# Norms of layers 1 to 3: ScalarE scales the first expert's rows, GpSimd adds to x, and VectorE takes the statistics one sequence later

## The chip, the cores and the metric

The kernel runs on one core of a Trainium2 chip. The metric is the device time in microseconds (us) of one execution; lower is better. Engines are called by the profile's short names: PE is TensorE (PEld its weight load), DVE is VectorE, ACT is ScalarE, POOL is GpSimd, SP is SyncE.

## The reference

The input is x, 8 sequences of 512 tokens of 128 channels, in fp32. Four layers follow, each with the same frame:

```
xn = _layernorm(x, axis=-1)
s = _Ln_attn_ref(xn, ...)            # a mixer: linear attention, a state space, T5 attention, ALiBi attention
g = _silu(_Ln_ffn_ref(xn, ...))      # a mixture of experts (layers 0 to 2) or a quantized FFN (layer 3)
x = x + s * g
```

`_layernorm` subtracts the mean over the 128 channels and divides by sqrt(variance + 1e-5). The frame's last line of one layer and the layernorm of the next are computed in one stage, and that stage is what the diff touches. The experts of layer 2 are chosen two for each token, so its g before the silu is the sum of two rows, each times its share:

```
w = jax.nn.softmax(top_v, axis=-1)[:, :, None]
out = (w * sel).sum(axis=1)
```

## The kernel before

x, s and g stay in SBUF as [128 partitions, 32 tiles, 128]. A tile is 128 tokens, a sequence is 4 tiles (TPS), and there are NB = 8 sequences. The program is a row of blocks, one stage each; a block ends when all engines have ended it, so the stages don't overlap.

`norm_block` stands at the head of each layer. Its loops run over the sequences b. For layers 1 to 3 (`combine`) it does this for each sequence:

- ACT takes silu of g into a buffer `gate`, a ring of 4 (L347).
- `scale(b)` on DVE: s = s * gate (L380), one 128x512 instruction with both inputs in SBUF.
- `add(b)` on DVE: x = x + s (L384), of the same size.
- `measure(b)` on DVE: four `bn_stats`, one for each tile (L392).
- `collect(b)` on DVE: four `bn_aggr` that make mean and variance of them (L398). It is issued one sequence late.

Only when all 8 sequences are collected does ACT take the root of all variances (L352). DVE then makes the reciprocal and one Newton step (L119 to L123) and normalizes tile by tile (L429), PE transposes (L129) and ACT copies the transposes out (L355). The root is thus a barrier inside the block.

The three blocks differ in where g comes from (`top`):

- L1norm (`top=0`): g lies in SBUF already.
- L2norm (`top=1`): SP gathers g from DRAM, without a ring. The block also builds a bias table for the next stage, in an object `Bias`: DVE lays it out first (L1546), POOL fills constants in `bias.make` (the last is the memset of L1573), SP writes and loads it, PE turns eight pieces, and ACT copies these out (L1609) ahead of its root.
- L3norm (`top=2`): SP gathers the rows of both experts into `rows`, a ring of 4 sequences (L286); from the fifth on it waits until `summed` says that the sequence four before was summed. `first_half(b)` on DVE multiplies the first expert's rows by their share (four `tensor_scalar` of 128x128, L365). `second_half(b)` on DVE adds the second expert's rows times their share (four `scalar_tensor_tensor`, L374), which have two inputs in SBUF.

Some instructions outside `norm_block` serve as prices. In layer 3's attention, ACT alternates Exp (L2205) with Identity (L2218, L2225) over all 8 sequences, and POOL subtracts one SBUF tensor from another (L2352). In layer 1's state-space stage POOL issues scattered transfers (L624) while DVE computes `ssm_y` from two SBUF tensors (L1451).

Every engine runs its instructions in the order in which they are written. The order on DVE in L3norm is first_half(b+1), scale(b), collect(b-1), add(b), second_half(b+1), measure(b). Two `@block.gpsimd` parts in one block run on POOL one after the other, in the order in which they stand in the source.

Of the kernel before, what the change touches and what calls it, by code (L numbers as in the profile page):

```python
# [19 lines left out]
ALU = mybir.AluOpType  # L20
ACT = mybir.ActivationFunctionType
# [4 lines left out]
TPS = SEQ // P  # L26
# [75 lines left out]
def cols(t, b):  # L102

    return t[:, bass.ds(b * SEQ, SEQ)]


def tiles(t, b):

    return t[:, bass.ds(b * TPS, TPS), :]
# [5 lines left out]
def inverse_root(nc, link, out, root, var, tmp):  # L115


    V = nc.vector
    link(V.reciprocal(out, root))  # L119
    link(V.scalar_tensor_tensor(tmp, var, EPS, out, ALU.add, ALU.mult))  # L120
    link(V.tensor_tensor(tmp, tmp, out, ALU.mult))
    link(V.tensor_scalar(tmp, tmp, -0.5, 1.5, ALU.mult, ALU.add))
    link(V.tensor_tensor(out, out, tmp, ALU.mult))  # L123
# [158 lines left out]
def gather(k, sp, b, top, dst):  # L282


    rows = k.answers[k.n_sorted * k.LAYER_ROWS - 2 * k.NT * P:k.n_sorted * k.LAYER_ROWS, :].rearrange("(t p j) d -> p t j d", p=P, j=2)
    sp.dma_start(dst, rows[:, b * TPS:(b + 1) * TPS, 0:top, :]).then_inc(k.got[b], 16)  # L286
    k.n_got[b] += 16


def norm_block(k, name, combine, router=None, logits=None, keep=None, top=0, stage=None, bias=None):  # L290
# [3 lines left out]
    nc, NB = k.nc, k.NB  # L294
    RING = 4
    HALF = NB // 2
    with ExitStack() as ctx:
        st = Stage(k, name, ctx)
        summed, half_sum = st.sem("summed"), st.sem("half_sum")
        gated, scaled, added, measured, collected = (st.sem(n) for n in ("gated", "scaled", "added", "measured", "collected"))  # L300
# [5 lines left out]
        rows = st.sb("rows", [P, RING, TPS, 2, P]) if top == 2 else None  # L306
# [3 lines left out]
        block = ctx.enter_context(nc.Block())  # L310
        arrived = [n + 16 for n in k.n_got]

        if top:
            @block.sync
            def _(sp):
                for b in range(NB):
                    if top == 2:
                        if b >= RING:
                            sp.wait_ge(summed, b - RING + 1)
                        gather(k, sp, b, 2, rows[:, b % RING])  # L320
                    else:
                        gather(k, sp, b, 1, tiles(k.g, b).unsqueeze(2))
                    if bias and b == 1:
                        bias.write(sp)
                if bias:
                    bias.load(sp)
                    bias.store_rows(sp)
# [6 lines left out]
        def xn(b, t):  # L334
            return keep[:, b * TPS + t, :] if keep is not None else xg[:, b % RING, t, :]

        @block.scalar
        def _(act):
            for b in range(NB):
                if combine:  # L340
                    if top == 2:
                        act.wait_ge(summed, b + 1)
                    elif top == 1:
                        act.wait_ge(k.got[b], arrived[b])
                    if b >= RING:
                        act.wait_ge(scaled, b - RING + 1)
                    nc.scalar.activation(gate[:, b % RING], tiles(k.g, b), ACT.Silu).then_inc(gated, 1)  # L347
            if bias:
                for n in range(bias.EARLY):
                    bias.move(act, n, flip_ps[n % 3])  # L350
            act.wait_ge(collected, NB)
            nc.scalar.activation(root[:], mv[:, :, 1], ACT.Sqrt, bias=k.eps[:]).then_inc(rooted, 1)  # L352
            for b in range(NB):
                act.wait_ge(turned, b + 1)
                nc.scalar.copy(cols(k.xnT, b), turn_ps[b % 4][:]).then_inc(moved, 1)  # L355
            if bias:
                bias.fill_rows(act)

        @block.vector
        def _(dve):  # L360
            def first_half(b):
                dve.wait_ge(k.got[b], arrived[b])
                for t in range(TPS):
                    tile = b * TPS + t
                    ins = nc.vector.tensor_scalar(k.g[:, tile, :], rows[:, b % RING, t, 0, :], k.share[:, 0, tile:tile + 1],  # L365
                                                  None, ALU.mult)
                ins.then_inc(half_sum, 1)

            def second_half(b):
                dve.wait_ge(half_sum, b + 1)  # L370
                for t in range(TPS):
                    tile = b * TPS + t
                    g = k.g[:, tile, :]
                    ins = nc.vector.scalar_tensor_tensor(g, rows[:, b % RING, t, 1, :], k.share[:, 1, tile:tile + 1], g,  # L374
                                                         ALU.mult, ALU.add)
                ins.then_inc(summed, 1)

            def scale(b):
                dve.wait_ge(gated, b + 1)
                nc.vector.tensor_tensor(tiles(k.s, b), tiles(k.s, b), gate[:, b % RING], ALU.mult).then_inc(scaled, 1)  # L380

            def add(b):
                dve.wait_ge(scaled, b + 1)
                nc.vector.tensor_tensor(tiles(k.x, b), tiles(k.x, b), tiles(k.s, b), ALU.add).then_inc(added, 1)  # L384

            def measure(b):
                if combine:
                    dve.wait_ge(added, b + 1)
                else:
                    dve.wait_ge(k.x_in[b], 16)  # L390
                for t in range(TPS):
                    ins = nc.vector.bn_stats(stat[:, b % RING, t, :], k.x[:, b * TPS + t, :])  # L392
                ins.then_inc(measured, 1)

            def collect(b):
                dve.wait_ge(measured, b + 1)
                for t in range(TPS):
                    ins = nc.vector.bn_aggr(mv[:, b * TPS + t, :], stat[:, b % RING, t, :])  # L398
                ins.then_inc(collected, 1)

            if bias:
                bias.lay_out(dve)
            if top == 2:
                first_half(0)
                second_half(0)
            for b in range(NB):
                if top == 2 and b + 1 < NB:
                    first_half(b + 1)
                if combine:
                    scale(b)  # L410
                if b >= 1:
                    collect(b - 1)
                if combine:
                    add(b)
                if top == 2 and b + 1 < NB:
                    second_half(b + 1)
                measure(b)
            collect(NB - 1)
            if bias:
                bias.sum_slopes(dve)  # L420
            dve.wait_ge(collected, NB)
            dve.wait_ge(rooted, 1)
            inverse_root(nc, Link(dve, chain), rstd[:], root[:], mv[:, :, 1], newton[:])
            for b in range(NB):
                if keep is None and b >= RING:
                    dve.wait_ge(turned, b - RING + 1)
                for t in range(TPS):
                    tile = b * TPS + t
                    ins = nc.vector.tensor_scalar(xn(b, t), k.x[:, tile, :], mv[:, tile, 0:1], rstd[:, tile:tile + 1],  # L429
                                                  ALU.subtract, ALU.mult)  # L430
                ins.then_inc(normed, 1)
            if E:
                dve.wait_ge(scored, 1)
                nc.vector.tensor_copy(logits[:].rearrange("p t e -> p (t e)"), logit_ps[:, 0:k.NT * E]).then_inc(read, 1)
# [905 lines left out]
def layer0(k, sb):  # L1340
# [8 lines left out]
    with ExitStack() as ctx:  # L1349
# [24 lines left out]
        def work(dve, link):  # L1374
# [4 lines left out]
            for j, dst in enumerate((gamma[:, 0:P], gamma[:, P:W], beta[:, 0:P], beta[:, P:W])):  # L1379
                link(V.tensor_copy(heads(dst), gb[:, j, :].unsqueeze(1).to_broadcast([P, HEADS, 8])))  # L1380

        setup_block(k, loads)
        norm_block(k, "L0norm", False, gate_w, k.logits, xn, stage=0)
        turn_block(k, "L0turn", 0, [(wT[:, 0:3 * P], [qkv_n[:, c, :] for c in range(3)]),
                                    (wT[:, 3 * P:5 * P], [p_n[:, c, :] for c in range(2)])], work)
# [583 lines left out]
def layer2(k, sb):  # L1969
# [5 lines left out]
    with ExitStack() as ctx:  # L1975
        table = Bias(k, ctx, w["rel_T"], skewed)
        norm_block(k, "L2norm", True, w["gate_wT"], k.logits, k.s, top=1, bias=table)
        route_block(k, "L2route", k.logits, w["gate_b"], 2, "pair", k.s_rows, 2, table)
# [477 lines left out]
```

## Time and profile before

| what | us |
|---|---|
| three runs: median (lowest to highest) | 2474.96 (2468.89 to 2475.29) |
| the profiled execution, its own time | 2463.91 |
| its span in the trace | 2462.2 |
| L1norm, from the first silu's table load to the last aggregate | 463.78 to 485.02 |
| L2norm, from its first instructions to the last aggregate | 677.83 to 701.19 |
| L3norm, from the first gather's issue to the last aggregate | 1903.08 to 1941.68 |

The span is what the trace covers; the execution's own time is 1.7 us longer. All times of day below are from the span's start. In a row of the timeline an engine's instructions of one kind are merged, and the duration is from the first one's start to the last one's end. Such rows overlap a little on one engine, since an instruction's start can lie before the end of the one ahead of it; the distance between two starts is the pitch.

### The profile page before, as it was taken

How to read it: one execution, taken by the hardware profiler on the slowest of the kernel's cores; microseconds unless marked ns; L12 is line 12 of the kernel's file. 1: busy time of each engine (PE TensorE's matmuls, PEld its weight loads, DVE VectorE, ACT ScalarE, POOL GpSimd, SP SyncE). 2: the span in 40 equal slices, each digit the busy share in tenths (PEclk: the TensorE clock that was granted, in tenths of full speed). 3: DMA queues.
4: the chain of work that ended last, by engine and by line, in shares of the span. 5: the costliest groups of instructions: out<-in, count | busy, mean ns of one | idle time of the engine just before them, and what ended most of it. 6: DMA issues, size and time to landing. Idle time of an engine off the chain costs nothing. (4 is left out here: it accounts for less than half of the span.)

```text
span 2462.2 us, 41326 instructions
## 1 busy us (share of the span) xinstructions
PE 2040.5 (83%) x14039; PEld 1319.4 (54%) x14039; DVE 1458.4 (59%) x4086; ACT 1179.5 (48%) x2380; POOL 443.8 (18%) x522
## 2 busy tenths in 40 slices
PE   3435998468759999999999999999796188989978
PEld 3223996347744555555555555555596034444447
DVE  4675223642166777777777777777464766666615
ACT  1122553234436666666666666666232205555563
POOL 0154551044410111111110000000065100000000
PEclk9866998768959999999999999999898558898899
DMA  3412662045460000000000000001175322322101
GB/s 128 130 41 92 230 228 81 9 136 179 153 172 20 10 10 10 10 10 10 10 6 1 1 1 1 1 1 53 61 254 175 102 71 83 104 66 76 51 4 35
DMA packets 120234, 173.06 MB, mean 70 GB/s; under 512 B 16136, under 2 KB 79344, under 8 KB 119584
## 3 DMA queue, kind: packets, MB, share of 16 engines
q1 hardware_dynamic: 108016, 141.38, 18.2%
q0 software_dynamic: 11584, 23.91, 2.8%
q10 hardware_dynamic: 432, 5.19, 0.5%
q8 instruction: 113, 1.85, 0.3%
q14 instruction: 89, 0.73, 0.1%
HBM read 68.27 MB, written 45.40 MB: 46 GB/s over the span
## 5 line engine op out<-in xcount | busy, mean ns | idle before, releaser
L1797 ACT ACTIVATE t_p<-t_p,t_low 128x512 f32<-128x512 f32 x512 | 369.3, 721 | 333.4 <-DVE t_low L1868 333.3
L1868 DVE CUSTOM_DVE_ANT_0 t_p<-bank,L_skewed 128x512 f32<-128x512 f32 x512 | 332.6, 687 | 276.8 <-PE bank L1690 276.8
L129 PE MATMUL pair<-ident,t_p 128*128 128x128 f32 x2048 | 279.9, 280 | 0.0
L129 PEld LDWEIGHTS pair<-ident,t_p 128*128 128x128 f32 x2048 | 219.0, 141 | 94.8 <-issue 92.6
L2205 ACT ACTIVATE alibi_p<-pair 128x1024 f32<-128x1024 f32 (+1 forms) x192 | 169.0, 884 | 164.6 <-PE pair L2092 164.4
L2264 DVE CUSTOM_DVE_ANT_0 alibi_junk<-bank,alibi_later 128x512 bf16<-128x512 f32 (+1 forms) x256 | 150.8, 623 | 95.2 <-PE bank L2104 92.8
L1947 POOL COPY t_wide<-t_inverse 128x512 f32<-128x512 f32 x64 | 39.1, 611 | 892.2 <-DVE t_inverse L1884 883.4
L2104 PE MATMUL bank<-alibi_k_aug,alibi_q_aug 32*128 32x512 f32 (+1 forms) x256 | 105.3, 559 | 36.7 <-DMA alibi_k_aug<-aug_k 16.8
L1690 PEld LDWEIGHTS bank<-t_k_hi,t_q_hi 64*128 64x128 f32 x512 | 47.7, 183 | 161.6 <-issue 149.6
L1690 PE MATMUL bank<-t_k_hi,t_q_hi 64*128 64x512 f32 x512 | 127.8, 496 | 3.5 <-DVE t_low L1868 3.2
L1712 PE MATMUL pair<-t_pT,t_v 128*64 128x512 f32 x512 | 123.8, 605 | 1.6 <-DVE t_hT L1891 1.6
L1712 PE MATMUL pair<-g,t_v 128*64 128x512 f32 x512 | 124.0, 605 | 0.0
L2151 PE MATMUL bank<-alibi_p,alibi_v_aug 128*32 128x512 f32 (+3 forms) x1024 | 100.2, 490 | 15.6 <-ACT g L2211 15.6
L1690 PE MATMUL bank<-t_k_lo,t_q_hi 64*128 64x512 f32 x512 | 101.7, 394 | 0.0
L1690 PE MATMUL bank<-t_k_hi,t_q_lo 64*128 64x512 f32 x512 | 100.8, 390 | 0.0
L1797 ACT ACTIVATION_READ_ACCUMULATOR t_p<-t_p,t_low 128x1 f32 x512 | 96.3, 188 | 0.0
L2080 PE MATMUL pair<-alibi_q_aug,alibi_k_aug 32*128 32x384 f32 (+3 forms) x512 | 95.6, 412 | 0.3 <-ACT alibi_p L2205 0.2
L742 PEld LDWEIGHTS pair<-L0moe_w,L0moe_hT 128*128 128x128 f32 x624 | 91.9, 193 | 6.3
L742 PE MATMUL pair<-L0moe_w,L0moe_hT 128*128 128x128 f32 x624 | 95.2, 276 | 0.0
L703 POOL DMA_INDIRECT answers<-L0moe_y,L0moe_at x78 | 75.5, 967 | 81.9 <-DVE L0moe_at L803 68.3
L1877 DVE COPY t_pT<-pair 128x512 f32<-128x512 f32 x128 | 87.8, 686 | 1.6 <-PE pair L129 1.6
L2080 PEld LDWEIGHTS pair<-alibi_q_aug,alibi_k_aug 32*128 32x128 f32 x512 | 49.2, 201 | 72.6 <-issue 37.3
(488 smaller groups left out, 4401.6 us busy)
## 6 DMA issues: line engine op xcount, KB each, us to landing
L0moe_w<-L_packed SPq DMA_DIRECT2D x39, 578.0 KB, 3.4
L2moe_w<-L_skewed SPq DMA_DIRECT2D x39, 450.0 KB, 3.1
L1moe_w<-L_packed SPq DMA_DIRECT2D x23, 578.0 KB, 3.4
alibi_q_aug<-aug_q SPq DMA_DIRECT2D x8, 1024.0 KB, 7.6
alibi_k_aug<-aug_k SPq DMA_DIRECT2D x8, 1024.0 KB, 8.1
L_skewed<-bias_table SPq DMA_DIRECT2D x16, 448.0 KB, 10.3
slots<-g ACTq DMA_DIRECT2D x3, 1690.0 KB, 11.9
L0moe_xs<-slots SPq DMA_DIRECT2D x39, 130.0 KB, 3.2
```

Source lines behind the costliest of these rows:

```text
L129: last = nc.tensor.transpose(out[0:piece.shape[1], j * P:j * P + piece.shape[0]], piece, ident[0:piece.shape[0], 0:piece.shape[0]])
L742: ins = nc.tensor.matmul(down_ps[i % 2][:, h * P:(h + 1) * P], hT[:, n % (2 * chunks), h * P:(h + 1) * P], w[:, i % DEEP, at:at + P], star ...
L1690: ins = nc.tensor.matmul(score_ps[h][:], left[rows[h], n % 2, tile], right[rows[h], n % 2, :], start=(j == 0), stop=(j == 2))
L1712: ins = nc.tensor.matmul(mix_ps[rows[h], :], v[:, n % 2, j, rows[h]], pT[n % 2][:, h, j, :], start=(j == 0), stop=(j == TPS - 1))
L1797: nc.scalar.activation(p[:, u % RING, :], p[:, u % RING, :], ACT.Exp, bias=low[:, u % 16:u % 16 + 1], scale=-1.0, accum_out=sums[:, n % 2, ...
L1868: nc.vector.tensor_tensor_reduce(out=p[:, u % RING, :], in0=score_ps[h][:], in1=skewed[:, (n % PAIRS) * 2 + h, start:start + SEQ], scale=- ...
L1877: nc.vector.tensor_copy(pT[n % 2][:, 0, :, t * P:(t + 1) * P], turn_ps[0][:].rearrange("p (j n) -> p j n", n=P)).then_inc(moved[0], 1)
L2080: nc.tensor.matmul(flip_ps[u % 2][:, r % 2, a:e], k_aug[rows(r), n % AUG, G, c * P:(c + 1) * P], q_aug[rows(r), n % AUG, G, c * P:SEQ], st ...
L2104: nc.tensor.matmul(bank[:, 0:w], q_aug[rows(r), b % AUG, G, t * P:w], k_aug[rows(r), b % AUG, G, 0:w], start=True, stop=True).then_inc(sco ...
L2151: ins = nc.tensor.matmul(mix_ps[rows(r), c * P:SEQ], v_aug[:, n % 2, c, 4 * G + r, :], p[:, slot, r % 2, a:e], start=(c == 0), stop=True, ...
L2205: nc.scalar.activation(p[:, u % P_RING, :, 0:w], flip_ps[u % 2][:, :, 0:w], ACT.Exp).then_inc(expd, 1)
L2264: nc.vector.tensor_tensor_reduce(out=junk[:, s % 2, 0:w], in0=score_ps[s % 2][:, 0:w], in1=later[:, SEQ - w:SEQ], scale=1.0, scalar=-HUGE, ...
```

## The change

It alters `norm_block` for layers 1 to 3; layer 0 keeps its order. ACT gets `first_half`, as an activation with function Identity and the share as its scale, one sequence ahead of the silu. POOL gets `add`. In L2norm that part stands behind `bias.make` on POOL. DVE keeps `second_half`, `scale`, `measure` and `collect`; `measure` comes one sequence later than before and `collect` two.

```diff
+        if combine:
+            @block.gpsimd
+            def _(pool):
+                for b in range(NB):
+                    pool.wait_ge(scaled, b + 1)
+                    nc.gpsimd.tensor_tensor(tiles(k.x, b), tiles(k.x, b), tiles(k.s, b), ALU.add).then_inc(added, 1)
+
         @block.scalar
         def _(act):
+            def first_half(b):
+                act.wait_ge(k.got[b], arrived[b])
+                for t in range(TPS):
+                    tile = b * TPS + t
+                    ins = nc.scalar.activation(k.g[:, tile, :], rows[:, b % RING, t, 0, :], ACT.Identity,
+                                               scale=k.share[:, 0, tile:tile + 1])
+                ins.then_inc(half_sum, 1)
+
+            if top == 2:
+                first_half(0)
             for b in range(NB):
+                if top == 2 and b + 1 < NB:
+                    first_half(b + 1)
                 if combine:
                     if top == 2:
                         act.wait_ge(summed, b + 1)
...
         @block.vector
         def _(dve):
-            def first_half(b):
+            def second_half(b):
                 dve.wait_ge(k.got[b], arrived[b])
-                for t in range(TPS):
-                    tile = b * TPS + t
-                    ins = nc.vector.tensor_scalar(k.g[:, tile, :], rows[:, b % RING, t, 0, :], k.share[:, 0, tile:tile + 1],
-                                                  None, ALU.mult)
-                ins.then_inc(half_sum, 1)
-
-            def second_half(b):
                 dve.wait_ge(half_sum, b + 1)
...
-            def add(b):
-                dve.wait_ge(scaled, b + 1)
-                nc.vector.tensor_tensor(tiles(k.x, b), tiles(k.x, b), tiles(k.s, b), ALU.add).then_inc(added, 1)
...
             if top == 2:
-                first_half(0)
                 second_half(0)
             for b in range(NB):
                 if top == 2 and b + 1 < NB:
-                    first_half(b + 1)
+                    second_half(b + 1)
                 if combine:
                     scale(b)
-                if b >= 1:
-                    collect(b - 1)
-                if combine:
-                    add(b)
-                if top == 2 and b + 1 < NB:
-                    second_half(b + 1)
-                measure(b)
+                    if b >= 1:
+                        measure(b - 1)
+                    if b >= 2:
+                        collect(b - 2)
+                else:
+                    measure(b)
+                    if b >= 1:
+                        collect(b - 1)
+            if combine:
+                measure(NB - 1)
+                collect(NB - 2)
             collect(NB - 1)
```

## Rows read from the trace of the kernel before

**Rows 1.** The page, its first line.

```profile
span 2462.2 us, 41326 instructions
```

**Rows 2.** Busy time of each engine in L1norm, L2norm and L3norm, up to the last aggregate.

```profile
463.78:485.02 21.24, 0.00 (x0) 0.00 (x0) 18.94 (x80) 7.17 (x10) 0.00 (x0) 0.50 0.00 1
677.83:701.19 23.36, 7.90 (x16) 3.75 (x16) 22.98 (x112) 10.05 (x16) 7.41 (x40) 0.59 0.83 283
1903.08:1941.68 38.60, 0.00 (x0) 0.00 (x0) 33.09 (x144) 6.32 (x9) 0.00 (x0) 0.50 0.36 109
```

**Rows 3.** Timeline of L1norm: start, duration, engine, line, what, count, idle before.

```profile
465.08 2.71 ACT L347 ACTIVATE L1norm_gate<-g 128x512 f32<-128x512 f32 x5
465.74 0.69 DVE L380 TENSOR_TENSOR s<-s,L1norm_gate 128x512 f32<-128x512 f32 x1 [9.49 <-ACT L1norm_gate L347]
...
477.44 0.67 DVE L380 TENSOR_TENSOR s<-s,L1norm_gate 128x512 f32<-128x512 f32 x1
478.03 0.37 DVE L398 BATCH_NORM_AGGREGATE L1norm_mv<-L1norm_stat 128x2 f32<-128x6 f32 x4
...
479.80 0.68 DVE L380 TENSOR_TENSOR s<-s,L1norm_gate 128x512 f32<-128x512 f32 x1
...
484.64 0.38 DVE L398 BATCH_NORM_AGGREGATE L1norm_mv<-L1norm_stat 128x2 f32<-128x6 f32 x4
```

**Rows 4.** Timeline of L2norm.

```profile
684.60 0.94 POOL L1573 MEMSET bias_steady<- 16x1024 f32 x1
...
700.81 0.38 DVE L398 BATCH_NORM_AGGREGATE L2norm_mv<-L2norm_stat 128x2 f32<-128x6 f32 x4
...
701.85 1.28 ACT L352 ACT_TABLE_LOAD   x1
```

**Rows 5.** Timeline of L3norm: its first sum, one turn of the loop, its end.

```profile
1908.45 0.88 DVE L365 TENSOR_SCALAR g<-L3norm_rows,share 128x128 f32<-128x128 f32 x4 [20.25 <-DMA L3norm_rows<-answers]
...
1934.72 0.87 DVE L365 TENSOR_SCALAR g<-L3norm_rows,share 128x128 f32<-128x128 f32 x4
1935.49 0.69 DVE L380 TENSOR_TENSOR s<-s,L3norm_gate 128x512 f32<-128x512 f32 x1
1936.09 0.38 DVE L398 BATCH_NORM_AGGREGATE L3norm_mv<-L3norm_stat 128x2 f32<-128x6 f32 x4
1936.38 0.67 DVE L384 TENSOR_TENSOR x<-x,s 128x512 f32<-128x512 f32 x1
1936.96 1.14 DVE L374 SCALAR_TENSOR_TENSOR g<-L3norm_rows,share,g 128x128 f32<-128x128 f32 x4
1938.01 0.87 DVE L392 BATCH_NORM_STATS2 L3norm_stat<-x 128x6 f32<-128x128 f32 x4
...
1941.30 0.38 DVE L398 BATCH_NORM_AGGREGATE L3norm_mv<-L3norm_stat 128x2 f32<-128x6 f32 x4
1941.71 0.32 ACT L352 ACTIVATE L3norm_root<-L3norm_mv,eps 128x32 f32<-128x32 f32 x1 [1.65 <-DVE L3norm_mv L398]
```

**Rows 6.** POOL's instructions of one line of layer 3: least, median and greatest ns.

```profile
L2352 POOL TENSOR_TENSOR alibi_lo<-alibi_full,alibi_hi x16: 1261/1268/1284, 1955.8 to 2277.3; 128x512 f32<-128x512 f32 x16
```

**Rows 7.** ACT's timeline in layer 0: two activations of 128x128 with an operand by pointer.

```profile
111.42 0.81 ACT L1270 ACTIVATE lin_root<-lin_mean,eps 128x128 f32<-128x128 f32 x2
```

**Rows 8.** Groups of instructions: ACT's table loads at line 2205, count, busy us, mean ns.

```profile
L2205 ACT ACT_TABLE_LOAD x1 | 1.3, 1283 | 0.0
```

**Rows 9.** The gathers of L3norm: KB of one, median us from issue to landing.

```profile
L3norm_rows<-answers SPq DMA_DIRECT2D x8, 512.0 KB, 4.6
```

**Rows 10.** POOL's timeline in layer 1's state-space stage.

```profile
527.30 1.66 POOL L624 DMA_INDIRECT slots<-L1t_rows,slot  x1 [0.30 <-issue]
...
551.38 0.97 POOL L624 DMA_INDIRECT slots<-L1t_rows,slot  x1 [0.30 <-issue]
```

**Rows 11.** DVE's timeline beside it.

```profile
528.33 0.75 DVE L1451 SCALAR_TENSOR_TENSOR ssm_y<-ssm_h,L_C,ssm_vg 128x512 f32<-128x512 f32 x1
...
551.63 0.75 DVE L1451 SCALAR_TENSOR_TENSOR ssm_y<-ssm_h,L_C,ssm_vg 128x512 f32<-128x512 f32 x1
```

## The prediction

> **What bounds the kernel now.** The page gives the span, 2462.2 us [rows 1]. The stages don't overlap, so the change is worth what it takes out of three short stretches, and I read those instead of the whole-kernel shares: first the busy times by stage, then the timeline of each stage. The three stretches last 21.2, 23.4 and 38.6 us, 83 us or 3.4% of the span [rows 2]. From the first silu on in L1norm, and from the first landed gather on in L3norm, DVE has no gap: its instructions follow start on start up to the last aggregate, and the root follows that aggregate at once (1941.68 to 1941.71, a hop of 0.03 us) [rows 3, 5]. So DVE's own instructions bound L1norm and L3norm. L2norm is another matter. Its last aggregate ends at 701.19, but ACT, busy with copies for the bias table, starts the root's table load only at 701.85 and has it at 703.13 [rows 4]. In L1norm ACT has long been ready when the statistics end. So in L2norm, DVE has 1.9 us of slack and nothing to win.
>
> **Prices.** By pitch, one turn of DVE's loop in L1norm is 477.44 to 479.80, 2.36 us: scale 0.59 and the rest 1.77 [rows 3]. Of the rest aggregates are 0.29; four statistics take 0.87 as a row [rows 5] and, by the overlap of 0.08 that the row of four aggregates shows (0.37 against 0.29), 0.79 as a pitch; so the add is worth 0.69. One turn of L3norm is first_half 0.77, scale 0.60, aggregates 0.29, add 0.58, second_half 1.05, statistics 0.79: 4.08 us [rows 5].
>
> The new places have these prices. POOL's add of 128x512 fp32 with two SBUF inputs: the same form, a subtract, takes 1.27 us, sixteen times within 0.02 [rows 6]. A hand-over by semaphore: 0.05, near the 0.03 read above. ACT's first_half, four 128x128 activations with a pointer operand: two of that shape take 0.81 [rows 7], so four take 1.6; below that lies the silu of the same 512 columns in one instruction, five in 2.71 or 0.54 each [rows 3]. I take 1.6, the row of the same shape. It shows only at the start; later ACT's turn is 1.6 plus a silu of 0.6, 2.2 us, under every turn of DVE worked out below. Silu and Identity alternate on ACT. Two table loads of 1.28 us [rows 4] a turn would lift ACT's turn to 4.8 us; but layer 3's attention alternates Exp and Identity in the same way with a single load [rows 8], so I price it at nothing.
>
> **The question that decides: can POOL's add run beside DVE's two-input instructions?** Removed from DVE are 8 adds in each block (0.69 in L1norm, 0.58 in L3norm) and 8 first_halves of 0.77 in L3norm. With POOL wholly independent DVE's turn would be 2.36 - 0.69 = 1.67 in L1norm and 4.08 - 0.58 - 0.77 = 2.73 in L3norm, both above POOL's 1.32. But scale and second_half read two SBUF tensors each. The trace has one hint. In layer 1's state-space stage a POOL instruction that took 1.66 us had a DVE instruction with two SBUF inputs fall into it; another, with the same DVE instruction in its second half, took 0.97 [rows 10, 11]. So the two engines may hold one another up but need not, and the two bounds are no hold-up and full exclusion. I take full exclusion between POOL's add and DVE's scale and second_half, and none with statistics and aggregates, which read one tensor.
>
> The Trainium skill says this outright: by "SBUF — State Buffer", section "Who interferes with whom", a DVE instruction with two SBUF inputs contends with a GpSimd instruction that reads SBUF, one of them waiting until the other ends, while a DVE instruction with one input outside the 2-port modes doesn't. No row here shows an add on both sides of it. By that rule the sum is the one under exclusion below; without it, the one under the first rival.
>
> **L1norm under exclusion.** scale(0) starts at 465.74 as before, scale(1) a pitch later, until 467.0. measure(0) is queued behind it and waits for add(0). POOL adds 467.0 to 468.3 and again to 469.6. DVE takes the statistics of sequence 0 beside the second add, and scale(2) waits until 469.6. From then on scale(b+1) waits for add(b), and add(b+1) for scale(b+1): a turn is 0.67 + 0.05 + 1.27 = 2.0, with statistics and aggregates (1.08) hidden beside POOL's add. scale(7) starts at 469.6 + 5 x 2.0 = 479.6, add(7) ends at 481.6. Behind it come a hop, four statistics and two groups of aggregates, 0.05 + 0.79 + 0.29 + 0.38 = 1.5: end 483.1 against 485.02. **Gain 1.9 us.** So most of the 0.69 a turn goes back into the wait for POOL.
>
> **L3norm under exclusion.** first_half(0) starts at 1908.45 on the same landing, lasts 1.6 instead of 0.88, so second_half(0) ends at 1911.25. ACT has first_half(1) in front of silu(0), until 1911.7; second_half(1) ends at 1912.8, scale(0) at 1913.5, add(0) at 1914.8, and second_half(2) waits for that. A turn is then 1.05 + 0.69 + 0.05 + 1.27 = 3.06. second_half(7) starts at 1914.8 + 5 x 3.06 = 1930.1. Then second_half 1.05, scale(6) 0.7, add(6) 1.3, scale(7) 0.7, add(7) 1.3, tail 1.5: 1936.7 against 1941.68. **Gain 5.0 us.** The gathers stay hidden: one lands 4.6 us after its issue [rows 9], and it is released four turns, 12 us, before ACT needs it. ACT at 0.54 for four columns blocks would add 1 us to the gain.
>
> **L2norm.** POOL's adds stand behind its constants, which end at 685.54 [rows 4], so measure(0) waits on DVE until add(0) ends at 686.9, with scale(2) and all the rest queued behind it. Under exclusion add(1) ends at 688.2, scale(7) starts at 688.2 + 5 x 2.0 = 698.2, add(7) ends at 700.2 and the last aggregate at 701.7: half a microsecond later than before, and 1.4 before ACT's table is loaded. The silus wait on a ring of 4 and end by 692, ahead of ACT's copies. **Gain 0**, with 1.4 us of cover; all that POOL's adds cost beyond it is paid in full.
>
> **The sum.** 1.9 + 0 + 5.0 = 6.9 us. The profiled execution took 2463.9 (span 2462.2 and 1.7 around it), so it would take 2457.0. That execution lies 11 us under the median of the runs, which shows how far single executions drift (0.4%); the difference goes onto the median: 2475.0 - 6.9 = **2468 us**. A measurement here tells about 0.3%, 7.4 us, from no change; the forecast falls just short of it.
>
> **The rivals.**
> - *POOL and DVE don't hold each other up.* For it: the POOL instruction that kept to 0.97 beside DVE's two-input one [rows 10, 11]. L1norm: add(0) ends at 467.8, measure(0) to 468.6, scale(2) there, turn 1.67, scale(7) at 477.0, end 480.5, gain 4.5. L3norm: turn 2.73 from second_half(3) at 1916.5, end 1933.6, gain 8.1. Together 12.6: **2462**. Where the exclusion holds for part of POOL's instruction only, the time lies between, about 2465.
> - *POOL's add grows beside DVE.* The stretched POOL instruction grew 1.66 / 0.97 = 1.7 times [rows 10]. 1.27 x 1.7 is 2.2, 0.9 more for each of 24 adds, all on the path: 24 x 0.9 - 1.4 (L2norm's cover) - 6.9 = 13 us slower than before, **2488**. It decides from 1.27 + 8.3 / 24 = 1.6 us an add, where the gain is gone, and from 1.9 us the kernel is slower by more than 0.3%. Against it: what stretched there was the issue of a scattered transfer, not arithmetic, and the sixteen subtracts are all alike.
> - *The work is taken off a path that doesn't bind.* That holds for L2norm and is in the sum. For L1norm and L3norm DVE's unbroken rows speak against it.
>
> **How the numbers follow.** Exclusion in full 0.60 (own range 2466 to 2471: hand-overs of 0.1 more for each add cost 1.6, ACT's bound and 0.1 less under exclusion for each add give 2.6, and the rest is drift); no hold-up 0.22 (2462); in part 0.08 (2465); POOL's add stretched 0.07 (2488); anything else, such as a drift between executions, 0.03. The range 2459 to 2473 holds the first three with their spread, and leaves out the stretched add. Faster by over 0.3%: the whole of the second case, most of the third, and four tenths of the first, since its centre is 0.5 us under the bound, together 0.50. Slower 0.07. Within 0.3%: 0.43.
>
> **What would show it.** POOL with 24 TENSOR_TENSOR of 1.27 us at the add's line. In L1norm, starts of scale 2.0 us apart (1.67 if nothing holds up), DVE idle or with a longer scale while POOL adds, end of the last aggregate 19.3 us after the table load instead of 21.2. In L2norm the first statistics after 686.9 and the root at the same distance as before from the block's start, 25.3 us. In L3norm second_halves 3.06 apart (2.73 if nothing holds up) and 33.6 us in place of 38.6. ACT's four Identity activations in 1.6 us, with no table load between. The prediction is wrong if scale and POOL's add are seen at full speed side by side, if an add takes over 1.6 us, or if ACT loads tables in L3norm.

## The result, and the profile after

The changed kernel took 2460.3 us (median of 19 runs, 2447 to 2482), the kernel before 2468.7 us in the same rounds (19 runs, 2460 to 2480): a ratio of 0.996, with a 95% interval of 0.9942 to 0.9978. It is faster by 0.4%, 8.4 us by the medians. The forecast was 6.9 us.

The profiled execution of the changed kernel is the longest of its 19, 2481.9 us, 18 us above that of before. So the page's totals don't show the gain; the stages do. First the page's first line, then the busy time of each engine in four stretches: L1norm from the first silu's table load, L2norm, L3norm, and layer 3's attention (columns as in [rows 2]: PE, PEld, DVE, ACT, POOL, granted PE clock, DMA share, GB/s).

```profile
span 2480.2 us, 41334 instructions
```

```profile
462.14:479.85 17.71, 0.00 (x0) 0.00 (x0) 14.46 (x72) 7.05 (x10) 9.75 (x8) 0.50 0.00 1
672.37:694.67 22.30, 7.05 (x14) 3.56 (x15) 18.72 (x104) 9.50 (x15) 16.77 (x48) 0.58 0.83 273
1897.22:1928.29 31.07, 0.00 (x0) 0.00 (x0) 23.75 (x104) 15.67 (x41) 9.49 (x8) 0.50 0.44 136
1939.97:2411.50 471.53, 409.96 (x4480) 207.47 (x4480) 251.35 (x907) 204.45 (x265) 29.86 (x28) 0.74 0.21 66
```

Against [rows 2] L1norm is 3.5 us shorter (17.7 for 21.2) and L3norm 7.5 (31.1 for 38.6). L2norm's statistics end 1.1 us sooner. The attention is 31 us longer than before. The same view of the kernel before reads:

```profile
1953.36:2393.86 440.50, 376.92 (x4480) 192.48 (x4480) 251.26 (x907) 203.96 (x265) 29.87 (x28) 0.82 0.22 71
```

DVE, ACT and POOL did the same work there, to 0.5 us; PE had 0.74 of its full clock in place of 0.82. Whether that comes from the change is asked below.

One turn of L1norm's loop in the changed kernel, in order of start (as [rows 3]):

```profile
468.20 1.17 POOL L342 TENSOR_TENSOR x<-x,s 128x512 f32<-128x512 f32 x1 [0.63 <-DVE s L392]
468.82 0.35 DVE L406 BATCH_NORM_AGGREGATE L1norm_mv<-L1norm_stat 128x2 f32<-128x6 f32 x4
469.10 0.82 DVE L392 TENSOR_TENSOR s<-s,L1norm_gate 128x512 f32<-128x512 f32 x1
469.85 0.86 DVE L400 BATCH_NORM_STATS2 L1norm_stat<-x 128x6 f32<-128x128 f32 x4
...
470.00 1.17 POOL L342 TENSOR_TENSOR x<-x,s 128x512 f32<-128x512 f32 x1 [0.63 <-DVE s L392]
```

The turn is 1.80 to 1.81 us. Scale's row starts at 469.10, inside POOL's add, and lasts 0.82 where it was 0.68. The statistics keep their 0.86 beside the next add. Each add waits 0.63 us for scale, and scale waits for the add: the two form the loop, as forecast, but a turn is 0.2 shorter than the 2.0 of the sum.

L3norm (as [rows 5]): its start, one turn, and its end.

```profile
1902.57 1.28 ACT L350 ACTIVATE g<-L3norm_rows,share 128x128 f32<-128x128 f32 x4 [21.90 <-DMA L3norm_rows<-answers]
...
1907.13 2.06 DVE L386 SCALAR_TENSOR_TENSOR g<-L3norm_rows,share,g 128x128 f32<-128x128 f32 x4
1907.28 1.24 POOL L342 TENSOR_TENSOR x<-x,s 128x512 f32<-128x512 f32 x1 [20.21 <-DVE s L392]
...
1916.38 1.22 DVE L386 SCALAR_TENSOR_TENSOR g<-L3norm_rows,share,g 128x128 f32<-128x128 f32 x4
1917.52 0.68 DVE L392 TENSOR_TENSOR s<-s,L3norm_gate 128x512 f32<-128x512 f32 x1
...
1918.12 0.86 DVE L400 BATCH_NORM_STATS2 L3norm_stat<-x 128x6 f32<-128x128 f32 x4
...
1918.90 0.35 DVE L406 BATCH_NORM_AGGREGATE L3norm_mv<-L3norm_stat 128x2 f32<-128x6 f32 x4
1919.18 1.21 DVE L386 SCALAR_TENSOR_TENSOR g<-L3norm_rows,share,g 128x128 f32<-128x128 f32 x4
...
1928.33 0.32 ACT L371 ACTIVATE L3norm_root<-L3norm_mv,eps 128x32 f32<-128x32 f32 x1 [3.18 <-DVE L3norm_mv L406]
```

The turn is 1916.38 to 1919.18, 2.80 us. The third second_half, at 1907.13, is the first to meet an add, and its four instructions take 2.06 instead of 1.14. What became of them one by one is in the view of the tile `L3norm_rows` (least, median, greatest ns), and of the adds in the view of the tile x:

```profile
L386 DVE SCALAR_TENSOR_TENSOR g<-L3norm_rows,share,g x32: 339/342/1268, 1904.0 to 1922.8; 128x128 f32<-128x128 f32 x32
```

```profile
L342 POOL TENSOR_TENSOR x<-x,s x24: 1160/1178/1550, 464.9 to 1925.7; 128x512 f32<-128x512 f32 x24
```

One `scalar_tensor_tensor` took 1268 ns instead of 342. One add, the first of L1norm, which met scale(1), took 1550 instead of 1178. Each side is held by the other.

In L2norm the root follows the table load, not the last aggregate (as [rows 4]):

```profile
694.04 0.63 DVE L406 BATCH_NORM_AGGREGATE L2norm_mv<-L2norm_stat 128x2 f32<-128x6 f32 x8
...
696.20 1.28 ACT L371 ACT_TABLE_LOAD   x1
697.50 0.32 ACT L371 ACTIVATE L2norm_root<-L2norm_mv,eps 128x32 f32<-128x32 f32 x1
```

From the block's first table load to the root are 25.1 us; before they were 25.3.

### The profile page after: what moved, and what is told of

Same layout as the page of the kernel before. It is cut to its first block and busy times, and to the rows that moved or that the text cites. A ratio compares the mean times of both kernels' runs of the same rounds, so it can differ in the third digit from the quotient of the medians.

```text
span 2480.2 us, 41334 instructions
## 1 busy us (share of the span) xinstructions
PE 2074.4 (84%) x14039; PEld 1335.6 (54%) x14039; DVE 1439.5 (58%) x4030; ACT 1188.4 (48%) x2412; POOL 468.6 (19%) x546
## 5 line engine op out<-in xcount | busy, mean ns | idle before, releaser
L2162 PE MATMUL bank<-alibi_p,alibi_v_aug 128*32 128x512 f32 (+3 forms) x1024 | 112.7, 544 | 13.9 <-ACT g L2222 13.9
L2091 PE MATMUL pair<-alibi_q_aug,alibi_k_aug 32*128 32x384 f32 (+3 forms) x512 | 103.3, 442 | 1.8 <-DMA alibi_q_aug<-aug_top 1.8
```

The costliest lines, as they stand in the source:

```text
L2091: nc.tensor.matmul(flip_ps[u % 2][:, r % 2, a:e], k_aug[rows(r), n % AUG, G, c * P:(c + 1) * P], q_aug[rows(r), n % AUG, G, c * P:SEQ], st ...
L2162: ins = nc.tensor.matmul(mix_ps[rows(r), c * P:SEQ], v_aug[:, n % 2, c, 4 * G + r, :], p[:, slot, r % 2, a:e], start=(c == 0), stop=True, ...
```

## The experiments

Two numbers of each profile serve for comparison: in L1norm from the start of scale(0) to the end of the last aggregate (19.3 us before, 15.8 changed), and in L3norm from the first use of a landed gather to the end of the last aggregate (33.2 and 25.7).

**Is it the two SBUF reads?** The silu's output goes to PSUM, for which the banks of the later transposes are free; scale then reads one SBUF tensor.

```diff
+        gate = [bank[:].rearrange("p (t d) -> p t d", d=P) for bank in k.banks[0:RING]]
...
-                    nc.scalar.activation(gate[:, b % RING], tiles(k.g, b), ACT.Silu).then_inc(gated, 1)
+                    nc.scalar.activation(gate[b % RING], tiles(k.g, b), ACT.Silu).then_inc(gated, 1)
...
-                nc.vector.tensor_tensor(tiles(k.s, b), tiles(k.s, b), gate[:, b % RING], ALU.mult).then_inc(scaled, 1)
+                nc.vector.tensor_tensor(tiles(k.s, b), tiles(k.s, b), gate[b % RING], ALU.mult).then_inc(scaled, 1)
```

> The changed kernel with the silu's output in four PSUM banks instead of SBUF, so that scale on VectorE reads one SBUF tensor and one PSUM tensor beside GpSimd's add. Theory A (the two SBUF reads of scale and GpSimd's reads exclude each other): scale's row falls from 0.82 to about 0.69 us, the turn in L1norm from 1.81 to 1.67, the stretch from scale(0) to the last aggregate from 15.8 to about 14.6; in L3norm second_half keeps its 1.2 us rows. Rival B (any GpSimd work, or the semaphore traffic, slows VectorE): scale keeps 0.82 and the turn 1.81.

The timeline of its L1norm:

```profile
469.94 1.17 POOL L342 TENSOR_TENSOR x<-x,s 128x512 f32<-128x512 f32 x1 [0.45 <-DVE s L392]
...
470.57 0.36 DVE L406 BATCH_NORM_AGGREGATE L1norm_mv<-L1norm_stat 128x2 f32<-128x6 f32 x4
470.85 0.65 DVE L392 TENSOR_TENSOR s<-s,bank 128x512 f32<-128x512 f32 x1
471.42 0.86 DVE L400 BATCH_NORM_STATS2 L1norm_stat<-x 128x6 f32<-128x128 f32 x4
471.58 1.18 POOL L342 TENSOR_TENSOR x<-x,s 128x512 f32<-128x512 f32 x1 [0.46 <-DVE s L392]
```

Scale is 0.65 us, though it still starts inside the add; the turn is 1.64, L1norm 14.3 us. L3norm was 25.5 us, against 25.7, with one `scalar_tensor_tensor` of 1271 ns. Theory A holds and B is out: the add, the semaphores and POOL's load are the same here. The adds show the other side of it:

```profile
L342 POOL TENSOR_TENSOR x<-x,s x24: 1166/1177/1243, 465.6 to 1923.3; 128x512 f32<-128x512 f32 x24
```

No add of 1550 ns is left, though the first one still meets scale(1); the 1243 is L3norm's first, which meets a second_half. This profiled execution took 2459.7 us.

**And for second_half.** In L3norm, ScalarE's first_half goes to two further PSUM banks as well.

```diff
+        half = k.banks[5:7]
...
-                    ins = nc.scalar.activation(k.g[:, tile, :], rows[:, b % RING, t, 0, :], ACT.Identity,
+                    ins = nc.scalar.activation(half[b % 2][:, t * P:(t + 1) * P], rows[:, b % RING, t, 0, :], ACT.Identity,
                                                scale=k.share[:, 0, tile:tile + 1])
...
-                    ins = nc.vector.scalar_tensor_tensor(g, rows[:, b % RING, t, 1, :], k.share[:, 1, tile:tile + 1], g,
+                    ins = nc.vector.scalar_tensor_tensor(g, rows[:, b % RING, t, 1, :], k.share[:, 1, tile:tile + 1],
+                                                         half[b % 2][:, t * P:(t + 1) * P],
                                                          ALU.mult, ALU.add)
```

> As the run before, and in L3norm ScalarE's first_half also writes to PSUM, so that second_half reads one SBUF and one PSUM tensor. Theory A: no two-input SBUF read is left on VectorE in the loops; second_half's row falls from 1.21 to 1.14, the turn in L3norm from 2.80 to 2.73, the stretch from the first landed gather to the last aggregate from 25.7 to about 25.2; with L1norm's 1.2 us that is 1.7 us below the changed kernel, and against the kernel before about 12.5 us, 0.5 per cent. Rival B: L3norm stays at 2.80 a turn and 25.7 us, whole time as the changed kernel's, 0.4 per cent under the kernel before.

The timeline of its L3norm, the same second_half as above and a later turn:

```profile
1906.12 1.12 DVE L387 SCALAR_TENSOR_TENSOR g<-L3norm_rows,share,pair 128x128 f32<-128x128 f32 x4
1906.24 1.18 POOL L343 TENSOR_TENSOR x<-x,s 128x512 f32<-128x512 f32 x1 [18.86 <-DVE s L394]
...
1913.89 1.08 DVE L387 SCALAR_TENSOR_TENSOR g<-L3norm_rows,share,bank 128x128 f32<-128x128 f32 x4
...
1916.56 1.08 DVE L387 SCALAR_TENSOR_TENSOR g<-L3norm_rows,share,pair 128x128 f32<-128x128 f32 x4
```

The third second_half lies nearly wholly beside an add and takes 1.12. The turn is 2.67, L3norm 23.7 us, better than the 25.2 expected, which had left out the stretched start. Ratio to the kernel before 0.9919 (0.9894 to 0.9943), medians 2454.5 and 2472.2 us. By the stages it is 5.0 + 9.5 = 14.5 us or 0.59% under the kernel before and 3.5 us under the changed one. The whole times don't show the 3.5 us by themselves: it was not timed in one round with the changed kernel, and the interval of that one's ratio in its second measurement (0.9909 to 0.9958, below) overlaps with this one's. By its stages this is the version to keep.

**Does it matter that POOL reads?**

```diff
+        spare = st.sb("spare", [P, 1152]) if combine else None
...
-                    nc.gpsimd.tensor_tensor(tiles(k.x, b), tiles(k.x, b), tiles(k.s, b), ALU.add).then_inc(added, 1)
+                    if b:
+                        pool.wait_ge(added, b)
+                    nc.gpsimd.memset(spare[:], 0.0).then_inc(added, 1)
```

> The changed kernel with GpSimd's add replaced by a memset of a spare buffer of 1152 columns (about 1.0 to 1.2 us), released and awaited in the same places; the sum x + s*g is left out. GpSimd then writes SBUF and reads none. Theory A: scale's row 0.69, turn 1.67 in L1norm and 2.73 in L3norm. Rival B: scale 0.82 and turn 1.81, as with the add.

```profile
465.83 1.06 POOL L345 MEMSET L1norm_spare<- 128x1152 f32 x1 [0.38 <-DVE s L395]
...
466.75 0.66 DVE L395 TENSOR_TENSOR s<-s,L1norm_gate 128x512 f32<-128x512 f32 x1
...
468.39 0.66 DVE L395 TENSOR_TENSOR s<-s,L1norm_gate 128x512 f32<-128x512 f32 x1
```

Scale reads two SBUF tensors, starts inside POOL's memset, and takes 0.66; the turn is 1.64, L1norm 14.1 and L3norm 23.7 us. Scale overlaps the memset by only 0.14 us there. The clearer case is the third second_half of L3norm, the one that the add had stretched to 2.06:

```profile
1905.29 1.14 DVE L389 SCALAR_TENSOR_TENSOR g<-L3norm_rows,share,g 128x128 f32<-128x128 f32 x4
1905.41 1.06 POOL L345 MEMSET L3norm_spare<- 128x1152 f32 x1 [20.22 <-DVE s L395]
```

It runs beside nearly the whole of a memset and takes 1.14, as if alone. So both conditions are needed, two SBUF inputs on DVE and a read on POOL. (A memset also differs from an add in doing no arithmetic; no run separates that from the reading.) The timeline alone of the changed kernel could not have told which.

**How long is the hold?** Each add in two instructions of two tiles.

```diff
-                    nc.gpsimd.tensor_tensor(tiles(k.x, b), tiles(k.x, b), tiles(k.s, b), ALU.add).then_inc(added, 1)
+                    for j in range(2):
+                        ins = nc.gpsimd.tensor_tensor(*(v[:, b * TPS + 2 * j:b * TPS + 2 * j + 2, :] for v in (k.x, k.x, k.s)), ALU.add)
+                    ins.then_inc(added, 1)
```

> The changed kernel with each add as two instructions of two tiles (256 columns) on GpSimd. If an instruction holds VectorE's two-input reads off for its whole length and no longer, then at the start of L3norm, where one scalar_tensor_tensor of 128 columns took 1.27 us instead of 0.34 because it met a whole add, none takes over 0.95, and two or more are stretched, as one gets in between the halves. In L1norm scale comes 0.9 us after the add's start, meets the second half and waits for its end: turn 1.18 plus the second instruction's overhead (0.1 to 0.2) plus 0.63, 1.9 to 2.0 us. If VectorE is held until GpSimd's whole work is done, the 1.27 stays or grows.

```profile
L388 DVE SCALAR_TENSOR_TENSOR g<-L3norm_rows,share,g x32: 329/344/772, 1902.1 to 1921.5; 128x128 f32<-128x128 f32 x32
```

The longest `scalar_tensor_tensor` fell from 1268 to 772 ns: DVE gets in between the halves. A pair of halves takes 1.32 us for 1.18, scale's row grew to 0.97 and the turn in L1norm to 1.95. L1norm was 16.9 and L3norm 26.6 us. So what holds DVE's reads is one instruction of POOL and not the whole of its work; cutting the work finer costs a second instruction's overhead on the path.

**The price of the add.**

> The forecast took GpSimd's add at 1.27 us, from layer 3's subtract of the same size; it measured 1.18. Here the two operations are swapped: the norms subtract (x - s) and layer 3's attention adds where it subtracted; the results are other numbers. If the price goes with the operation, the norms' instruction rises to 1.26 and the attention's falls to 1.18, and the turn in L1norm rises from 1.81 to about 1.89. If it goes with the place (shape of the operands, in-place output), the norms keep 1.18 and 1.81 and the attention 1.27.

```profile
L342 POOL TENSOR_TENSOR x<-x,s x24: 1162/1180/1553, 464.7 to 1924.3; 128x512 f32<-128x512 f32 x24
```

The norms kept 1.18 with a subtract, the attention's instruction kept a mean of 1.27 with an add, and the stretches were 15.8 and 25.7 us. So the price goes with the operands or where they lie, not with the operation. What of them makes the 0.09 us (an output in place, rows of 130 elements in s) wasn't tried.

**L2norm.** With the old order and the adds on DVE in this block alone:

> The changed kernel with L2norm's adds back on VectorE in the old order. If L2norm is bound by ScalarE's copies, as the prediction had it, the time from its first table load to the root is unchanged at 25.1 us, though the last aggregate moves from 22.3 to about 23.4 us after that load. Rival: the gain or loss of L2norm is part of the result, and the root moves with the last aggregate by over 1 us.

```profile
694.90 0.38 DVE L411 BATCH_NORM_AGGREGATE L2norm_mv<-L2norm_stat 128x2 f32<-128x6 f32 x4
...
695.64 1.28 ACT L372 ACT_TABLE_LOAD   x1
696.94 0.32 ACT L372 ACTIVATE L2norm_root<-L2norm_mv,eps 128x32 f32<-128x32 f32 x1
```

The last aggregate ended 23.6 us after the block's first table load instead of 22.3, and the root came 25.3 after it instead of 25.1. The 1.3 us by which the edit ends L2norm's statistics sooner do not reach the root, as forecast. In the other profiles the root comes 24.4 to 25.4 us after the load, for it waits for ACT's copies; two profiles of one kernel differ by 0.4 to 0.5 us in it (25.3 and 24.9 before, 25.1 and 24.7 changed), so a smaller effect can't be told.

**The parts alone.** First the add on POOL with first_half left on DVE. The cut shows the order of DVE's loop against that of the changed kernel; first_half itself is back on DVE as it was before:

```diff
             for b in range(NB):
                 if top == 2 and b + 1 < NB:
-                    second_half(b + 1)
+                    first_half(b + 1)
                 if combine:
                     scale(b)
                     if b >= 1:
                         measure(b - 1)
                     if b >= 2:
                         collect(b - 2)
+                    if top == 2 and b + 1 < NB:
+                        second_half(b + 1)
```

> GpSimd adds and the statistics come one sequence later, but first_half stays on VectorE (in L3norm: first_half, scale, statistics, aggregates, second_half). L1norm as in the changed kernel, turn 1.81 and 15.8 us. L3norm: VectorE's turn 4.08 - 0.58 = 3.50 if second_half starts behind the end of GpSimd's reads, 3.6 with a tenth of waiting; from the first landing to the last aggregate 33.2 - 4 = about 29.5 us. The rival for L3norm's unexpected size, that ScalarE's faster first_half made most of it: then this run keeps less than 3 us of L3norm's 7.5.

Then first_half on ACT with the add left on DVE; the cut is against the kernel before:

```diff
+            if top == 2:
+                first_half(0)
             for b in range(NB):
+                if top == 2 and b + 1 < NB:
+                    first_half(b + 1)
                 if combine:
                     if top == 2:
                         act.wait_ge(summed, b + 1)
```

> The kernel before with first_half on ScalarE alone; add stays on VectorE in the old order. L1norm as before (turn 2.36, 19.3 us). L3norm: turn 4.08 - 0.77 = 3.31 us and about 33.2 - 7 x 0.77 + 0.4 at the start = 28.2 us. The two parts alone would then give 3.7 and 5.0 in L3norm, together 8.7 against the 7.5 that both show at once: the rest is the waiting for GpSimd. If the parts add up to 7.5 exactly, nothing is lost there.

The first gave 15.8 us in L1norm and 31.0 in L3norm, with a turn of 3.58, and a ratio of 0.9938 (0.9909 to 0.9968). The second gave 19.3 and 29.2, with a turn of 3.31, and 0.9984 (0.9958 to 1.0009). The turns do add up: 0.50 and 0.77 off 4.08, both together 1.28. The stretches don't (2.2 + 4.0 for 7.5), since each part pays its own start and end: seven turns at 0.50 would be 3.5, at 0.77 5.4, at 1.28 9.0, so 1.3, 1.4 and, for both, only 1.5 us go there. My expectation of 29.5 had left this out, and that of 28.2 had counted 0.4 us of it. The rival that ACT's part makes most of L3norm is right in its number (2.2 is less than 3), but POOL's part is a full 0.50 a turn.

**Does the change slow the attention?** Both kernels again, unchanged:

> The changed kernel once more, for the drift of whole executions. If the 18 us by which its profiled execution was longer than that of the kernel before are TensorE's granted clock in layer 3's attention and no work of the change, this profile again has 15.8 and 25.7 us in L1norm and L3norm, while the attention's length follows its granted clock (440 us at 0.82, 472 at 0.74). If the change itself slows the attention, the attention is again near 470 us.

> The kernel before once more. L1norm 19.3 us and L3norm 33.2 us again; layer 3's attention on the same line of length against granted clock as the changed kernel's, at whatever clock this execution gets. If the kernel before always has 440 us and the changed one more, the change slows the attention.

The attention in the changed kernel again, and in the kernel before again:

```profile
1938.60:2384.70 446.10, 382.00 (x4480) 195.86 (x4480) 251.27 (x908) 203.93 (x265) 29.88 (x28) 0.81 0.22 70
```

```profile
1951.50:2399.00 447.50, 384.40 (x4480) 195.85 (x4480) 251.10 (x907) 203.86 (x265) 29.86 (x28) 0.80 0.22 69
```

All twelve profiles, each with its attention's length and granted clock:

```
clock 0.82: 440.5 (before), 439.6, 438.7 (swapped, halves)     clock 0.81: 446.1 (changed, again)
clock 0.80: 447.5 (before, again), 446.2, 447.1 (both in PSUM, POOL writes only)
clock 0.78 to 0.79: 452.0, 450.1, 451.3 (silu in PSUM, add on POOL only, half on ACT only)   clock 0.74: 471.5 (changed), 471.7 (L2norm as before)
```

The length follows the clock, whatever the norms were like, and the same changed kernel had 0.74 once and 0.81 once. No: the 31 us are drift between executions. Outside the attention the kernel before took 2021.7 and 2019.8 us, the changed one 2008.6 and 2008.2: 12.4 less by the means, of which the two norms are 11.0. The repeat's ratio was 0.9933 (0.9909 to 0.9958), the first measurement's 0.996 (0.9942 to 0.9978); 11.0 of 2462 is 0.9955, inside both. The runs of the repeat's rounds (12 changed, 28 before) have mean granted clocks of 0.880 to 0.898. Two straight lines of one slope through their times against the clock put the changed kernel 10.6 us (9.1 to 12.1) below the kernel before at the same clock. The same lines for the version with both in PSUM (11 and 16 runs) give 11.8 us (9.9 to 13.7), less than the 14.5 of its stages; where the difference goes is open.

## Why the prediction was right or wrong

The time, 2460.3 us, lies in the range of 2459 to 2473. That it does owes something to luck: the forecast started from a median of 2475.0, and the kernel before took 2468.7 in the rounds of the result, 6.3 us less. The central forecast was off in kind: 6.9 us, just inside what can't be told from no change, where 8.4 us was measured and the stages show 11.0. The stages' 11.0 also lies outside the range given for full exclusion, which ended at 6.9 + 2.6 = 9.5 us. The mechanism was right and its sizes were too dear: of the 4.1 us that were missing, about half belong to the turn and half to the starts and ends of the two loops.

- **The step that was mis-sized is the turn under exclusion, "0.67 + 0.05 + 1.27 = 2.0" in L1norm and 3.06 in L3norm.** Measured: 1.81 and 2.80. The add took 1.18 us, not the 1.27 of layer 3's subtract, which the swap showed to be no matter of add or subtract. The rest is the hand-over from POOL to DVE: I had let DVE start only when the add's row was over, and paid the whole row of scale or second_half behind it. In the trace that row starts 0.27 before the add's ends, and scale's ends 0.55 us after it, 0.11 less than the free 0.66; the first `scalar_tensor_tensor` of second_half ends 0.15 us after it, 0.19 less than the free 0.34. Two accounts are open: the add lets go before its row ends, or DVE's instruction goes through its own start while it waits. The second fits better, since the saving differs between the two and what is left grows with the columns (512 and 128); no run tests it. The 1.6 us an add, "where the gain is gone", was never near.
- **The start of each loop.** In L1norm scale(2) ended 4.0 us after scale(0)'s start, as against 4.5 forecast, for the first add's row starts beside scale(1) and ends 1.0 us after it, where I had put 1.3. In L3norm four activations took 1.28 us, not 1.6: 0.385 each with a pitch of 0.29, where the row priced had shown no overlap. The third second_half began 4.6 us after the first landing, just before the add, and one of its four instructions got in; I had all of it wait until 6.35. It ended at 6.6, not at 7.4. At the end of the fourth second_half 1.0 us had been won on the forecast, in the four turns behind it 1.0 more and at the end 0.4, together, before rounding, the 2.5 by which L3norm (7.5) beat the forecast (5.0). In L1norm 0.5 at the start, 1.0 in the turns and 0.1 in the last add lift the forecast's 1.9 to 3.5.
- **Which instructions exclude one another** was right in each part: scale and second_half with the add, statistics and aggregates not. The Trainium skill, "SBUF — State Buffer", section "Who interferes with whom", has the same rule with both conditions, and the runs agree: 0.82 us with two SBUF inputs against a read, 0.65 with one, 0.66 against a write. The first rival, no hold-up, is out for the changed kernel. Its own sum, 12.6 us, was too small for the same reasons as mine: the two runs without the exclusion show 14.5 and 14.8. So the exclusion costs 3.5 us of what could be had, where the prediction put 12.6 - 6.9 = 5.7. The measured 11.0 is nearest the number of the rival "in part" (2465), but the exclusion is whole, only cheaper.
- **L2norm** was right: 0, with the statistics of sequence 0 held until POOL's constants were made. From the last aggregate (694.67) to the loaded table (697.48) the cover was 2.8 us, not 1.4, by the shorter turn.
- **POOL's add stretched beside DVE** happened at the start of L1norm, where an add met scale(1) (1550 ns), and, less, at that of L3norm (1237 ns); in the loops its rows are 1.17 to 1.19.
- **No table loads** between Silu and Identity: none in the timeline. Right.

**The hint of [rows 10, 11] was misread.** The prediction put the 1.66 us of POOL's transfer down to `ssm_y`. But another DVE instruction with two SBUF inputs, the scan, was running when that transfer was issued at 527.30, and had 0.89 us left. When the transfer of 0.97 was issued at 551.38, the scan beside it had 0.12 left:

```profile
526.97 1.22 DVE L1447 TENSOR_TENSOR_SCAN ssm_h<-L_decay,ssm_vg 128x512 f32<-128x512 f32 x1 [7.24 <-ACT ssm_vg L1435]
...
550.28 1.22 DVE L1447 TENSOR_TENSOR_SCAN ssm_h<-L_decay,ssm_vg 128x512 f32<-128x512 f32 x1 [4.97 <-ACT ssm_vg L1435]
```

All five transfers of that stage that took over 1 us (1.22 to 1.72) were issued with 0.44 to 0.94 us of a scan left, and what they took beyond 0.97 (0.25 to 0.75) grew with it. So the trace of before already showed POOL waiting for a running instruction of DVE, and the factor of 1.7 by which the second rival stretched the add reads as such a wait, not as slower work. `ssm_y` began a quarter into the transfer of 0.97 and neither grew; why these two get on is open.

The Trainium skill gives, in "ScalarE: Activation LUTs", section "What ACT_TABLE_LOAD costs", about 186 ns + 0.833 ns for each column, 93 for a pointer operand, and an overlap of 93 back to back. For four instructions of 128 columns that is an estimate of 1.26 us; the trace has 1.28. Priced by it, each of the two first_halves ahead of the first add would have been 0.3 us shorter in the sum.

## What to carry to other kernels

When work is moved from DVE to POOL, list the DVE instructions beside it that read two SBUF tensors: these and POOL's reads take turns, whole instruction by whole instruction, and the loop between them, not either engine's sum, sets the pace. Put one of the two inputs in PSUM if ACT or PE makes it anyway; here that cost nothing and brought back 3.5 us in the two stages, which the whole times don't yet confirm. And where whole executions drift by more than the change is worth, compare the stages it touches in several profiles, with the granted clock of the other stages beside them.

## What was not expected of the hardware

The exclusion shows in the trace as long rows, not as idle time: scale 0.82 for 0.66, one `scalar_tensor_tensor` 1268 ns for 342, one add 1550 for 1178. An idle engine before a row would not have given it away. The changed kernel's attention took 446 and 472 us in two executions, with PE's granted clock at 0.81 and 0.74 of full; what sets that clock in one execution and not in the other stays open.
